# Sixteen-head attention in a language-model tower: P made from transposed scores, row maxima from a first product, row sums by products with ones

### What does this kernel compute?

```python
def _L0_attn_ref(x, wq, wk, wv, wo, bq, bk, bv):
    NUM_HEADS, NUM_KV_HEADS, HEAD_DIM = 16, 2, 32      # G = 8 query heads to a key head
    ...
    q = (x @ wq.T + bq).reshape(b, l, Hq, Dh)          # l = 512, x is 512 wide
    k = (x @ wk.T + bk).reshape(b, l, Hkv, Dh)
    v = (x @ wv.T + bv).reshape(b, l, Hkv, Dh)
    q = apply_rope(q)
    k = apply_rope(k)
    ...
    scores = jnp.einsum('bhgqd,bhkd->bhgqk', q, k) * scale
    scores = jnp.where(causal[None, None, None, :, :], scores, -jnp.inf)
    attn = jax.nn.softmax(scores, axis=-1)
    out = jnp.einsum('bhgqk,bhkd->bhgqd', attn, v)
    ...
    return out @ wo.T
```

### What does the change do?

The scores are computed twice. The first product serves the maxima alone: VectorE writes the masked, negated scores back to PSUM and keeps the extreme of every row, four heads to a tile. TensorE turns these columns into rows, which are kept as an upper and a lower fp32r part. The second product has keys on partitions (two heads, up to two key blocks, 512 columns in a bank); the causal mask and the row extremes are added in PSUM by further products, and ScalarE's exponential writes P, already transposed, to SBUF. The row sums are a product of P with ones in the same layout as the output; ScalarE inverts them by a logarithm and an exponential. The centring of the rows and the upper parts of `bw_W` go from VectorE to ScalarE, the lower parts of q and k from VectorE to GpSimd, and some slots shift.

```diff
+            dve.tensor_scalar(ident[:].bitcast(F32R), ahead[:], 0.0, None, ALU.is_equal).then_inc(ident_ok, 1)
             dve.tensor_scalar(mask[:, SEQ - P:], ahead[:], 0.0, MASKED, ALU.is_gt, ALU.mult).then_inc(mask_ok, 1)
             dve.wait_ge(in_ids, 16)
...
-    TURN, APPLY = 3, 5
-    NP = 4
+    MAX_TURN, AGAIN, APPLY = 1, 6, 7
-    STEPS = {("norm", 0): -7, ("turn", 0): -6, ("turned", 0): -6, ("left", 0): -5, ("leave", 0): 4, ("rope", 0): 7, ("halve", 0): 8, ("lower", 0): 9}
-    STEPS |= {("project", t): 2 * t - 3 for t in range(DT)}
-    for i, at in enumerate((12, 14, 16, 20, 23)):
+    STEPS = {("norm", 0): -7, ("turn", 0): -6, ("turned", 0): -6, ("left", 0): -5, ("leave", 0): 5, ("rope", 0): 8, ("halve", 0): 10, ("lower", 0): 10}
+    STEPS |= {("project", t): 2 * t - 2 for t in range(DT)}
+    for i, at in enumerate((13, 14, 17, 20, 23)):
...
-    BLK = (7, 10, 15)
+    BLK = (3, 8, 11, 19, 24, 27, 35, 40, 43, 51, 56, 59)
...
-    INVERT, SPREAD, SPLIT, OUT = -APPLY + 1, -1, 1, 3
+    SPLIT, OUT = 1, 3
     ADD = OUT + GROUPS
+    HALF = SIDE // 2
+    LOW = 32
+    units = [(p, kk) for p in range(U // HALF) for kk in range((p * HALF // HQ + 2) // 2)]
...
-        Pr = [m.sb(f"Pr{i}", [P, SEQ]) for i in range(NP)]
+        XN = m.sb("XN", [P, D])[:]
...
-        O_n = spread
+        least = [m.sb(f"least{i}", [P, LOW]) for i in range(2)]
+        top_rows = [m.sb(f"top_rows{i}", [2 * LOW, P], F32R) for i in range(2)]
+        mask_r = m.sb("mask_r", [P, P], F32R)
+        pick, ones = m.sb("pick", [2 * LOW, SIDE, P], F32R), m.sb("ones", [P, DH])
+        rden, O_n = m.sb("rden", [P, P]), m.sb("O_n", [P, D])
...
+        ident_r = ident[:].bitcast(F32R)
...
+        O_cols, D_cols = O_bank[:, 0:P], O_bank[:, P:2 * P]
+        max_cols = lambda g: O_bank[0:2 * LOW, bass.ts(2 + g % 2, P)]
...
+        def unit_at(s):
+
+            p, kk = divmod(s - AGAIN, HALF)
+            return units.index((p, kk)) if (p, kk) in units else None
+
+        def blocks_of(u):
+
+            p, kk = units[u]
+            return range(2 * kk, min(2 * kk + 2, p * HALF // HQ + 1))
...
             def project(j, step, i):
                 if step == "leave":
                     turn_halves(j)
+                if step == "lower":
+                    r = raw[:].rearrange("p (h c) -> p h c", c=DH)
+                    k = slice(HQ, HQ + HKV)
+                    pool.wait_ge(st_hi, 2 * j + 2)
+                    pool.tensor_tensor(stack[:, k, 1::2], r[:, k].unsqueeze(2).to_broadcast([P, HKV, 2, DH]), stack[:, k, 0::2].bitcast(F32), ALU.subtract).then_inc(st_lo, 1)
+                    for i in range(2):
+                        q = bass.ts(i, HQ // 2)
+                        pool.tensor_tensor(stack[:, q, 2:4], r[:, q].unsqueeze(2).to_broadcast([P, HQ // 2, 2, DH]), stack[:, q, 0:2].bitcast(F32), ALU.subtract)\
+                            .then_inc(st_lo, 1)
...
             def slot(s):
-                if (i := piece_at(s)) is not None:
-                    blk.lower(pool, i)
-                if (j := tile_at(s, INVERT)) is not None:
-                    pool.wait_ge(rden_ok, j + 1)
-
-                    pool.wait_ge(roped, min(j + 2, QT))
-                    pool.tensor_copy(wide.rearrange("p (h c) -> p h c", c=DH), rden[:, j % 2].unsqueeze(2).to_broadcast([P, HQ, DH])).then_inc(widened, 1)
                 if (j := tile_at(s, SPLIT)) is not None:
-                    pool.wait_ge(o_norm, j + 1)
+                    pool.wait_ge(o_norm, (j + 1) * GROUPS)
                     pool.wait_ge(o_hi, j + 1)
                     pool.tensor_tensor(O_l[:].rearrange("p g n -> p (g n)"), O_n[:], O_h[:].rearrange("p g n -> p (g n)").bitcast(F32),
                                        ALU.subtract).then_inc(o_lo, 1)
+                if (i := piece_at(s)) is not None:
+                    blk.lower(pool, i)
 
...
@@ -625,34 +666,51 @@
                 n = width(w)
-            def turn(w):
-                pe.wait_ge(p_done, w + 1)
-                pe.wait_ge(pt_odd if w % 2 else pt_even, w // 2)
-                for k in range(w // HQ + 1):
-                    mm = pe.transpose(T_bank[w % 2][:, bass.ts(k, P)], Pr[w % NP][:, bass.ts(k, P)], ident[:])
-                mm.then_inc(pt_done, 1)
+            def turn_maxima(f):
+                if f == 0:
+                    pe.wait_ge(consts_ok, 5)
+                pe.wait_ge(s_max, (f + 1) * SIDE)
+                pe.wait_ge(top_lo, f)
+                pe.wait_ge(o_norm, groups_before(f * SIDE + SIDE - 1 + MAX_TURN))
+                for first in (0, LOW):
+                    mm = pe.matmul(max_cols(f)[first:first + LOW], least[f % 2][:], ident[:], start=True, stop=True)
+                mm.then_inc(top_done, 1)
+
+            def again(u):
+
+                p, kk = units[u]
+                w, f = p * HALF, p * HALF // SIDE
+                j, h = divmod(w, HQ)
+                to, ks = T_bank[u % 2], blocks_of(u)
+                by_block = to[:, 0:len(ks) * HALF * P].rearrange("p (k h n) -> p k h n", h=HALF, n=P)
+                pe.wait_ge(top_lo, f + 1)
+                pe.wait_ge(p_done, max(u - 1, 0))
+                for i, k in enumerate(ks):
+                    pe.matmul(to[:, bass.ts(i, HALF * P)], K_s[:, h // G, bass.ts(k, P)], Q_s[:, bass.ds(w % RING, HALF)].rearrange("p h n -> p (h n)"),
+                              start=i == 0, stop=False)
+                if ks[-1] == j:
+                    pe.matmul(by_block[:, len(ks) - 1], ident_r, mask_r[:].unsqueeze(1).to_broadcast([P, HALF, P]), start=False, stop=False)
+                for r in range(HALF):
+                    mm = pe.matmul(by_block[:, :, r], pick[:, w % SIDE + r], top_rows[f % 2][:].unsqueeze(1).to_broadcast([2 * LOW, len(ks), P]),
+                                   start=False, stop=r == HALF - 1)
+                mm.then_inc(t_done, 1)
 
             def apply(f):
                 j, g = divmod(f, GROUPS)
-                pe.wait_ge(pt_even, (f + 1) * SIDE // 2)
-                pe.wait_ge(pt_odd, (f + 1) * SIDE // 2)
-                pe.wait_ge(o_norm, j)
+                pe.wait_ge(p_done, units_before((f + 1) * SIDE // HALF))
+                pe.wait_ge(o_norm, f)
+                pe.wait_ge(top_lo, maxima_before(f * SIDE + SIDE - 1 + APPLY))
                 for k in range(j + 1):
                     for r in range(SIDE):
                         kv = (g * SIDE + r) // G
-                        mm = pe.matmul(O_bank[r * DH:(r + 1) * DH, bass.ts(g, P)], V[:, k, bass.ts(kv, DH)], PT[f % 2][:, k, r],
-                                       start=k == 0, stop=k == j)
+                        pe.matmul(O_cols[r * DH:(r + 1) * DH], V[:, k, bass.ts(kv, DH)], PT[f % 2][:, k, r], start=k == 0, stop=k == j)
+                for k in range(j + 1):
+                    for r in range(SIDE):
+                        mm = pe.matmul(D_cols[r * DH:(r + 1) * DH], ones[:], PT[f % 2][:, k, r], start=k == 0, stop=k == j)
                 mm.then_inc(pv_done, 1)
-
...
+                if (f := maxima_at(s)) is not None:
+                    turn_maxima(f)
+                if (u := unit_at(s)) is not None:
+                    again(u)
...
             def project(j, step, i):
+                if step == "norm":
+                    if j >= 2:
+                        act.wait_ge(x_done, j - 1)
+                    else:
+                        act.wait_ge(moments.ok, QT)
+                    act.activation(minus[:, j:j + 1], mv[:, j, 0:1], ACT.Copy, scale=-1.0).then_inc(mean_ok, 1)
+                    act.wait_ge(mean_ok, j)
+                    act.activation(XN, H[:, j], ACT.Identity, bias=minus[:, j:j + 1]).then_inc(centred, 1)
...
-                        act.wait_ge(s_done, max(j * HQ + i * SIDE - RING, 0))
+                        act.wait_ge(t_done, units_before(max(j * HQ + i * SIDE - RING, 0) // HALF))
...
             def slot(s):
-                if (j := tile_at(s, SPREAD)) is not None:
-                    act.wait_ge(r_done, j + 1)
-                    act.wait_ge(o_lo, j)
-                    act.copy(spread[:], X_bank[:]).then_inc(r_out, 1)
...
-                if 0 <= s - TURN < U and (s - TURN) % 2 == 0:
-                    w = s - TURN
-                    act.wait_ge(pt_done, w + 1)
-                    act.wait_ge(pv_done, max(w // SIDE - 1, 0))
-                    act.copy(turned_to(w), turned_from(w)).then_inc(pt_even, 1)
-                if s < U:
-                    j, h = divmod(s, HQ)
-                    n, one = width(s), slice(s % NP, s % NP + 1)
-                    act.wait_ge(s_masked, s + 1)
-                    act.wait_ge(rden_ok, max(j - 1, 0))
-                    act.activation(Pr[s % NP][:, 0:n], Pr[s % NP][:, 0:n], ACT.Exp, bias=least[:, one], scale=-1.0, accum_out=den[:, j % 2, h:h + 1])\
-                       .then_inc(p_done, 1)
+                if (f := maxima_at(s)) is not None:
+                    act.wait_ge(top_done, f + 1)
```

(121 more changed lines are left out.)

36 lines of the change are left out of this document (10 added, 26 removed).

### Where does the old version spend its time?

The page is one execution under the profiler, slowest core; times in us unless marked ns, Lnnn a source line. Parts: engine busy times, 40 slices in busy tenths (PEclk is TensorE's granted clock), DMA queues, the critical chain, the costliest instruction groups (busy, mean ns, idle before and its releaser), DMA issues. The chain is left out here.

```text
span 433.5 us, 7398 instructions; the slowest of 8 cores (429.8 to 433.5 us)
## 1 busy us (share of the span) xinstructions
PE 373.6 (86%) x2476; PEld 316.4 (73%) x2476; DVE 271.3 (63%) x683; ACT 234.3 (54%) x572; POOL 170.3 (39%) x131
## 2 busy tenths in 40 slices
PE   1899999884848779878799998679999989999996
PEld 0788889773727568656577777569888878999995
DVE  2565656654484766987878486779988733544424
ACT  2376866431455747786644344379878543644510
POOL 0265945200034433533411033135433360798750
PEclk9999999998867999999999999979999999999999
DMA  5940000001970003100012000069300431985001
GB/s 125 273 155 2 2 2 0 2 0 28 298 259 2 2 0 63 25 3 0 2 38 97 2 1 2 0 169 272 124 2 0 145 100 50 278 282 170 2 0 48
DMA packets 24773, 32.71 MB, mean 75 GB/s; under 512 B 4640, under 2 KB 15008, under 8 KB 24608
## 3 DMA queue, kind: packets, MB, share of 16 engines
q1 hardware_dynamic: 24208, 31.71, 24.3%
q10 hardware_dynamic: 528, 0.52, 0.5%
HBM read 31.71 MB, written 0.52 MB: 74 GB/s over the span
## 5 line engine op out<-in xcount | busy, mean ns | idle before, releaser
L787 DVE CUSTOM_DVE_ANT_0 at_Pr<-at_S_bank,all_mask 128x128 f32<-128x128 f32 (+3 forms) x64 | 30.7, 487 | 25.5 <-PE at_S_bank L629 25.5
L961 POOL TENSOR_TENSOR bw_W_l<-bw_W_in,bw_W_h 128x1024 fp32r<-128x1024 f32 x12 | 28.5, 2376 | 41.2 <-DVE bw_W_h L957 41.2
L1439 POOL TENSOR_SCALAR ba_Pr<-ba_Pr,ba_rden 128x256 f32<-128x256 f32 (+1 forms) x32 | 26.9, 839 | 42.8 <-DVE ba_rden L1597 42.8
L732 ACT ACTIVATE at_Pr<-at_Pr,at_least 128x128 f32<-128x128 f32 (+3 forms) x64 | 36.0, 563 | 9.6 <-DVE at_least L787 9.2
L172 POOL TENSOR_TENSOR tok_E_l<-all_H,tok_E_h 128x512 fp32r<-128x512 f32 x16 | 20.8, 1301 | 42.5 <-ACT tok_E_h L302 21.4
L635 PE MATMUL at_T_bank<-all_ident,at_Pr 128*128 128x128 f32 x160 | 28.9, 281 | 1.0 <-DVE at_PT L793 0.6
L1529 ACT ACTIVATE ba_Pr<-ba_Pr,ba_least 128x256 f32<-128x256 f32 (+1 forms) x32 | 19.7, 617 | 13.5 <-DVE ba_least L1587 13.2
L1710 POOL TENSOR_TENSOR bw_W_l<-bw_W_in,bw_W_h 128x2048 fp32r<-128x2048 f32 x4 | 18.4, 4612 | 20.1 <-ACT bw_W_h L1700 20.1
L629 PE MATMUL at_S_bank<-at_K_s,at_Q_s 128*128 128x128 f32 (+3 forms) x64 | 24.5, 394 | 1.7 <-DVE at_least L787 1.6
L73 PE MATMUL ft_Q_bank<-tok_W_h,tok_ET_l 128*128 128x256 f32 x64 | 20.7, 323 | 3.4 <-DVE tok_W_l L386 2.1
L635 PEld LDWEIGHTS at_T_bank<-all_ident,at_Pr 128*128 128x128 f32 x160 | 20.2, 142 | 4.6 <-issue 1.4
(11 more groups left out here) (343 smaller groups left out, 1377.8 us busy)
## 6 DMA issues: line engine op xcount, KB each, us to landing
bw_W_in<-in_blk_w SPq DMA_DIRECT2D x6, 1024.0 KB, 14.7
bw_W_in<-in_blk_wo SPq DMA_DIRECT2D x8, 512.0 KB, 10.4
ew_W_in<-in_wg SPq DMA_DIRECT2D x4, 512.0 KB, 7.8
ew_W_in<-in_wu SPq DMA_DIRECT2D x4, 512.0 KB, 8.8
ew_Wd_in<-in_wd SPq DMA_DIRECT2D x4, 512.0 KB, 10.8
bw_W_in<-in_wg SPq DMA_DIRECT2D x4, 512.0 KB, 4.7
bw_W_in<-in_wu SPq DMA_DIRECT2D x4, 512.0 KB, 5.8
bw_W_in<-in_wd SPq DMA_DIRECT2D x4, 512.0 KB, 6.8
```

The source lines that it names most:

```text
L732: act.activation(Pr[s % NP][:, 0:n], Pr[s % NP][:, 0:n], ACT.Exp, bias=least[:, one], scale=-1.0, accum_out=den[:, j % 2, h:h + 1])\
L787: dve.tensor_tensor_reduce(out=Pr[s % NP][:, 0:n], in0=S_bank[s % 2][:, 0:n], in1=mask[:, SEQ - n:SEQ], scale=-SCALE, scalar=-MASKED, op0= ...
L961: pool.tensor_tensor(self.piece(self.W_l, i), self.piece(self.W_in, i), self.piece(self.W_h, i).bitcast(F32), ALU.subtract).then_inc(self. ...
L1439: pool.tensor_scalar(Pr[w % NP][:, 0:n], Pr[w % NP][:, 0:n], rden[:, one], 1.0, ALU.mult, ALU.mult).then_inc(p_norm, 1)
```

### How long did it take before?

| what | value |
|---|---|
| time, median of 3 runs | 437.53 us (437.41 to 438.9) |
| the profiled execution: time, span | 435.26 us, 433.5 us |
| busy share of the span | TensorE 86%, VectorE 63%, ScalarE 54%, GpSimd 39% |
| first to last score of the stage | 116.4 to 211.3 us |
| transposes of P, L635, x160 | 28.9 us busy, 281 ns mean |
| mask, scale and extreme, L787, x64 | 30.7 us busy, 487 ns mean |
| exponentials, L732, x64 | 36.0 us busy, 563 ns mean |
| copies of P: ScalarE L726 x32, VectorE L793 x31 | 13.5 us, 14.9 us |
| splits of q and k on VectorE, L777 and L778 | 6.9 us, 1.1 us |
| upper parts of `bw_W` on VectorE, L957, x12 | 8.7 us |

### What did the forecast say?

TensorE was taken to bound the attention stage: +20 us of work against 20 us idle, first two tiles gaining 2 to 3 us together, last two growing about 3 each. Sum about +3.5 us: 441 us, range 430 to 451.

### What happened to the run time?

New time over old: 1.0577, so slower.

| what | before | after |
|---|---|---|
| median time in the comparison | 438.21 us | 463.39 us |
| ratio | | 1.0577 (95% interval 1.0534 to 1.0621) |
| the profiled execution: time, span of the slowest core | 435.26, 433.5 us | 462.96, 460.8 us |
| TensorE busy, share of the span | 373.6 us, 86% | 414.6 us, 90% |
| VectorE, ScalarE busy | 271.3, 234.3 us | 252.7, 235.5 us |

The kernel is 5.8% slower, 25.2 us. The stretches of the attention stage answer to the earlier trace rows; the first table is core 2, the slowest, the second is core 1, whose clock was almost that of the kernel before over the whole span (0.966 against 0.963). Columns: the engines' busy time, the granted clock, the DMA share and GB/s. A granted clock of 0.50 is the lower of TensorE's two levels (1.2 of 2.4 GHz); the values between are stretches that hold both.

What follows compares the result with a forecast made beforehand.

Steps and rivals of the forecast that it cites:

- TensorE bounds the stage, and the change gives it more: Attention stage: TensorE is the longest engine or within 0.2 us of it, and gets more to do.
- The direction, slower, and its reason: Whole kernel: about +3.5 us, as added TensorE work exceeds idle time in the last two tiles; chance of slower 0.52.
- the price of the products that add the maxima, and of their neighbours: Attention stage: products 0.12 us apart; key blocks 9.6 us, mask 3.8 us, 96 products with the maxima about 10 us.
- +20 us of TensorE work: Attention stage, net: about 40 us added, less 18 for transposes of P and 1.5 for spread transposes.
- Turning the maxima: Attention stage: TensorE work of turning the maxima into rows, estimated at 4 us.
- the sums: Attention stage: products with ones repeat the V products and add about 12.5 us of TensorE work.
- Waits shrink in the first two tiles: First and second row tile of the attention stage: TensorE waits less; the two gain 2 to 3 us together.
- The last two tiles grow by about 3 us each: Third and fourth row tile: 5 to 6 us more TensorE work each against 3.4 us idle; each grows about 3 us.
- Two more slots of lag at the stage's end nearly vanish: End of the attention stage: two more slots of lag cost almost nothing.
- The clock of 0.66 in the first tile rises with more work: First two tiles, if idle times and engine exchanges set them: they lose 8 us, about 431 us; chance of faster 0.34.
- VectorE loses some 30 us: VectorE: some 30 us of work leaves it (odd copies of P, weight casts, splits of q and k).

### Why was the prediction wrong in size?

The main cause, stated outright: the kernel is slower by 25.2 us (438.21 to 463.39 us) because TensorE, already the fullest engine, was given 33 us more to do in the attention stage and had 23 us of idle time there, of which it could use 13. On a core whose clock hardly changed (core 1), its work from the first score to the next stage went from 80.6 to 113.2 us and its idle time from 22.8 to 9.8; the stage grew by 19.5 us. The rest of the loss is a later start of the stage (2.7 us on that core) and, on the slowest cores, more time at the lower clock.

Below, the held time of a product is the time from its start to the start of the next one, idle time left out; 0.50 is the lower of the two levels of the granted clock.

- **"TensorE bounds the stage, and the change gives it more": right.** In the third and fourth tile it is busy for 57.8 of 58 us. With the products that add the maxima left out, the kernel took 443.7 us in a single run; with the row sums' products left out for all but the first group of heads, 455.44 us. The table below shows that the stage follows what TensorE holds.
- **The direction, slower, and its reason: right.** Forecast were +3.5 us and 441 us, in a range up to 451; measured was 463.39.
- **The step that failed: the price of the products that add the maxima, and of their neighbours.** The forecast had +20 us of TensorE work. It priced key-block, mask and maxima products at the 0.12 us from start to start that products of 256 columns over 128 rows show in a row of their kind. The maxima's products contract 64 rows, and there the starts lie 0.22 us apart and the product ahead of them takes 0.21. The 96 of them held 20.4 us where 10 were forecast, the key-block products 13.6 instead of 9.6, the mask 6.9 instead of 3.8. Turning the maxima, an estimate without a row, held 5.7 instead of 4; the sums held 11.1 where 12.5 were forecast. That is 57.7 us added for 40 forecast, against 23.2 removed for 19.5; other products of the stage hold 1.9 us less, and 32.6 us are left.
- **Shown by a run:** with 64 rows of zeros added, so that these products contract 128 rows, and nothing else of the arithmetic changed, the kernel took 451.16 us, 1.031 times the kernel before instead of 1.058: 11 to 12 of the 25 us. TensorE's work in the stage then is 99.9 us, 19.3 more than before, close to the +20 of the forecast. The Trainium skill, "TensorEngine Tiling (Array Packing)", section "Key Properties", says that a change of tiling mode, not of the tile alone, drains TensorE. The traces agree, with a price at each change of shape: the last product ahead is held 0.09 us longer, and its successor's weights load only as that successor starts (222.72 us for both, where otherwise the load comes 0.11 us earlier); the first product behind holds 0.10 to 0.11 us more, over 64 rows (0.22 instead of 0.12) and over 128 rows (0.34 instead of 0.24 at 512 columns) alike. Why it needs both was not tested.
- **"Waits shrink in the first two tiles": right in kind, but the tiles did not get shorter.** They were to gain 2 to 3 us together. TensorE's idle time in them fell from 13.8 to 7.4 us on core 1, and the two tiles took 51.7 us instead of 47.3, as held time grew by more. In the whole stage idle time fell by 13.0 us; the forecast had 20 us given and about 16 taken up.
- **"The last two tiles grow by about 3 us each": they grew by 3.0 and 6.5 us on core 1.** Together they took 58.0 us instead of 48.5, and 51.3 with the maxima over 128 rows.
- **"Two more slots of lag at the stage's end nearly vanish": they do not.** From the last score to the next stage it took 7.6 us before and 13.2 after, with TensorE holding 11.1 of them; with the maxima over 128 rows it is 12.2.
- **The start of the stage was no term of the forecast.** The first score came 2.7 us later on core 1, and 2.2 to 6.3 us later over all cores. On core 1 GpSimd makes the new constants from 103.99 to 110.2 us, where the input of the first tile's rotation was ready at 108.40: 1.8 us. The other causes seen there are a stage ahead that ended 0.9 us later and a changed order on VectorE; no run tells them apart.
- **"The clock of 0.66 in the first tile rises with more work", the way to a faster kernel: did not happen.** The first tile ran at 0.66 again on the slowest core and the second at 0.72, where it had been 0.93. On that core the stage took 127.1 us, on the core with an unchanged clock 122.9. The time at half the clock comes with a gap in TensorE's work in both kernels: before, TensorE is idle for 5.79 us up to 128.17 us (core 6) and the clock is 0.50 from 124 to 136; after, on core 1, it is busy for 1.99 of the 4 us from 124 on and the clock is 0.50 from 128 to 140. Now more work falls into such time.
- **"VectorE loses some 30 us": it lost 18.6 us** (271.3 to 252.7 us busy), as it was also given the lower parts of the maxima and a product per group in place of one per tile. In the last two tiles, where it waits for TensorE, the loss was worth nothing. Of the work that left it one piece counts, the centring of the rows: with all that was moved back on VectorE the kernel took 473.37 us, 10 us more than the change, and with the centring alone kept on ScalarE 461.48 us. The forecast had not named it.

The stage on single cores with much the same time at the clock of 0.50, in us:

| kernel | core | at 0.50 | TensorE holds | idle | stage |
|---|---|---|---|---|---|
| before | 1 | 17.1 | 80.6 | 22.8 | 103.4 |
| after | 1 | 13.7 | 113.2 | 9.8 | 122.9 |
| maxima over 128 rows | 1 | 13.7 | 99.9 | 11.7 | 111.6 |
| sums left out | 4 | 13.7 | 103.8 | 9.7 | 113.5 |
| maxima not added | 4 | 13.7 | 89.4 | 15.2 | 104.5 |
| all moved splits back on VectorE | 1 | 20.5 | 114.5 | 15.4 | 130.0 |
| the same, centring left on ScalarE | 5 | 13.7 | 112.4 | 10.0 | 122.5 |

With 128 rows in place of 64 the kernel still loses some 14 us (451.16 against 436.77 us). On core 1, 11.9 us longer than before, the loss lies mostly where the forecast had nothing: 4.5 us ahead of the first score and 4.7 behind the last one; the four tiles lose 3.6 us together, and the rest gains 0.7. Leaving the sums out as well brought 445.49 us. Still open are a form of the kernel that needs no products for the maxima, and the constants made earlier; neither was tried.

### What carries over to other kernels?

Where a change trades work of other engines for work of the fullest one, first take the idle time that the fullest engine has in that stage: beyond it every added microsecond is paid. Price an added matmul by rows of its own shape between neighbours of another shape, and add the price of the change of shape on both sides; a short contraction can be dearer than one padded with zeros to the full rows. Give the lead-in and the tail of the stage terms of their own. And before a small VectorE instruction on the way to TensorE is called free, look at what GpSimd runs beside it and what VectorE has ahead of it.

### What did the runs show of the hardware?

- Products over 64 rows between products over 128 rows: 0.22 us apart and 0.21 us for the one ahead; padded to 128 rows 0.12 and 0.11 us, for twice the rows. The product behind them, of 512 columns, took 0.34 us, padded 0.24. The weight loads of the 64-row products start with their product or 0.11 us ahead of it, the second one 0.11 us after the first product's start; in a row of 128-row products each load starts with the product ahead of it.
- The same toll at a change from 128 columns of the array to 32: in the kernel with padded maxima, the pair ahead of the V products took 0.33 us (208.87 to 209.20), ahead of a full product 0.24.
- A VectorE subtraction of a per-row scalar, 128x512 fp32 in SBUF, took 0.49 us alone and 2.32 and 2.45 us beside a GpSimd subtraction of 2.34 us, ending 0.28 us after it. The Trainium skill, "SBUF — State Buffer", section "Who interferes with whom", tells of a pair of SBUF ports that GpSimd and some VectorE forms hold for a whole instruction; the trace agrees, with VectorE as the one that started second.
- Pauses of TensorE of 5.1 and 3.4 us in one run went with 14 us at a granted clock of 0.51 and 8 us at 0.57. That kernel was 10 us slower, where its added idle time in the stage was 5.6 us on that core; with the centring kept on ScalarE the 10 us were gone. What share the clock had was not tested by itself.
